# First expert layer of a vision tower: token weights spread one tile later on TensorE, second products four tiles behind

## What was changed

The spread product leaves `hidden` and becomes a function of its own, called for tile n - 1 after the four products of tile n. The second products trail the hidden tiles by four instead of two. The calls that happen once per group move with them: the transposes of the token weights from k = 8 to 9 and out of the hidden part, those of the output from 5 to 6, ScalarE's copies from 2 to 4 and from 8 to 10, and VectorE's additions from 5 and 6 to 6 and 7.

```diff
                 for p in range(2):
                     ins = nc.tensor.matmul(PS[:, 2 + ba, 0:GW], m.w3[:, p, k * P:(k + 1) * P], W16[:, 0, tok], start=(p == 0), stop=(p == 1))
                 ins.then_inc(m.b, 1)
+
+            def spread_weights(gi, k):
+
+                n = gi * HT + k
+                ba, tok = n % 2, slice(gi * GW, (gi + 1) * GW)
                 if n >= 2:
                     pe.wait_ge(m.h, n - 1)
                 if k == 0:
...
-            LATE = 2
+            LATE = 4
             pe.wait_ge(m.ws, 1)
             pe.wait_ge(m.xw, GT + 2)
             spread(0)
@@ -1106,12 +1111,14 @@
                 gi, k = n // HT, n % HT
                 if gi < GT:
                     hidden(gi, k)
-                    if k == 8 and gi + 1 < GT:
-                        spread(gi + 1)
+                if 0 < n <= GT * HT:
+                    spread_weights((n - 1) // HT, (n - 1) % HT)
+                if k == 9 and gi + 1 < GT:
+                    spread(gi + 1)
                 g2, k2 = (n - LATE) // HT, (n - LATE) % HT
                 if n >= LATE and (k2 % 2 == 1 or k2 == HT - 1):
                     second(g2, k2 // 2)
-                if k == 5 and gi:
+                if k == 6 and 0 < gi < GT:
                     back(gi - 1)
             back(GT - 1)
 
@@ -1135,9 +1142,9 @@
...
-                if k == 2 and gi:
+                if k == 4 and gi:
                     keep(gi - 1)
-                if k == 8 and gi + 1 < GT:
+                if k == 10 and gi + 1 < GT:
                     spread(gi + 1)
             keep(GT - 1)
 
@@ -1176,8 +1183,8 @@
                 if n + 1 < GT * HT:
                     gate(n + 1)
                 weigh(n)
-                if gi and k in (5, 6):
-                    add(gi - 1, k - 5)
+                if gi and k in (6, 7):
+                    add(gi - 1, k - 6)
```

## What the kernel has to compute

```python
HID = int(8 / 3 * 64)          # 170
weights = jnp.sum(tp[..., None] * jax.nn.one_hot(ti, NE, dtype=flat.dtype), axis=1)
out = jnp.zeros_like(flat)
for e in range(NE):            # NE = 8
    hh = jax.nn.silu(flat @ w1[e].T) * (flat @ w3[e].T)
    out = out + weights[:, e:e + 1] * (hh @ w2[e].T)
return x + out.reshape(Bx, Tx, Cx)
```

## Where the time went without the edit

| | |
|---|---|
| median of three runs | 3193.27 us (3191.56 to 3198.94) |
| profiled execution | 3196.86 us, span 3194.6 us |
| first and last spread product of the stage | 2237.9 and 2644.1 us |
| granted TensorE clock, 2237 to 2340 us | 0.97 of full speed |
| granted TensorE clock, 2340 to 2645 us | 1.00 |
| busy in 2340 to 2440 us | TensorE 84.88, VectorE 62.96, ScalarE 38.09 us |

### Its profile

The page is one execution under the profiler, slowest core; times in us unless marked ns, Lnnn a source line. Parts: engine busy times, 40 slices in busy tenths (PEclk is TensorE's granted clock), DMA queues, the critical chain, the costliest instruction groups (busy, mean ns, idle before and its releaser), DMA issues.

```text
span 3194.6 us, 50390 instructions
## 1 busy us (share of the span) xinstructions
PE 2563.1 (80%) x19151; PEld 1133.7 (35%) x19151; DVE 1976.1 (62%) x3649; ACT 1463.5 (46%) x2768; POOL 350.1 (11%) x358
## 2 busy tenths in 40 slices
PE   4279999999999569999999999996888884642350
PEld 1044444444443333444444443334333332221240
DVE  7646555555554676888878887514666668872014
ACT  3144555555555624667766877543333333021110
POOL 5300000000000030000000000000800000413426
PEclk9659999999999757999977999755999996855685
DMA  1300000000000000000000000000000000000213
GB/s 53 93 1 1 1 1 1 1 1 1 1 1 1 1 32 1 2 2 2 2 2 2 2 2 2 2 1 1 1 1 1 1 1 26 0 0 9 49 38 45
DMA packets 49561, 30.46 MB, mean 10 GB/s; under 512 B 43886, under 2 KB 45596, under 8 KB 48956
## 3 DMA queue, kind: packets, MB, share of 16 engines
q1 hardware_dynamic: 44332, 21.05, 2.6%
q0 software_dynamic: 5008, 6.40, 1.1%
HBM read 16.25 MB, written 12.13 MB: 9 GB/s over the span
## 4 chain that ended last, share of the span: by engine, by line
PE 67%; DVE 14%; POOL 6%; issue 6%; ACT 4%; DMA 1%; SPq 1%; POOLq 0%; DVEq 0%; ACTq 0%; PEldq 0%
PE PS L679 10%; PE PS L1989 9%; PE PS L1967 9%; PE PS L643 8%; PE PS L1977 7%; PE PS L662 7%; PE PS L1089 3%; DVE A L866 2%; POOL A L2108 2%; ACT A L1137 2%; POOL XN L1718 2%; DVE A L1160 2%; POOL expert_rows L1712 2%; PE PS L1067 2%; PE PS L665 2%
## 5 line engine op out<-in xcount | busy, mean ns | idle before, releaser
L866 DVE TENSOR_REDUCE A<-PS 128x2 f32<-128x512 f32 (+1 forms) x1156 | 717.5, 671 | 210.7 <-PE PS L662 101.2
L782 ACT ACTIVATE A<-PS 128x512 f32<-128x512 f32 (+1 forms) x1220 | 616.2, 543 | 306.3 <-PE PS L643 183.1
L2293 DVE TENSOR_REDUCE A<-PS 128x1 f32<-128x384 f32 x726 | 398.8, 556 | 331.3 <-PE PS L1977 314.6
L2090 ACT ACTIVATE A<-PS,A 128x384 f32<-128x384 f32 x726 | 417.4, 581 | 351.5 <-PE PS L1967 330.1
L662 PE MATMUL PS<-A 48*128 48x256 f16 (+1 forms) x2312 | 488.7, 296 | 11.1 <-DVE A L866 7.4
L643 PE MATMUL PS<-A 50*128 50x256 f16 (+2 forms) x2440 | 460.8, 278 | 5.6 <-ACT A L782 4.0
L679 PE MATMUL PS<-A 128*17 128x256 f32 (+2 forms) x4880 | 383.1, 387 | 0.0
L1977 PE MATMUL PS<-A 128*128 128x384 f16 x1452 | 354.5, 328 | 1.4 <-ACT A L353 0.7
L1967 PE MATMUL PS<-A 128*128 128x384 f16 x1452 | 355.4, 329 | 0.0
L1989 PE MATMUL PS<-A,XN 128*64 128x384 f32 x1452 | 324.2, 513 | 0.0
L643 PEld LDWEIGHTS PS<-A 50*128 50x128 f16 x2440 | 186.5, 98 | 270.2 <-ACT A L782 190.6
(11 more groups left out here) (370 smaller groups left out, 2549.5 us busy)
## 6 DMA issues: line engine op xcount, KB each, us to landing
expert_rows<-zeros POOLq DMA_DIRECT2D x1, 3072.0 KB, 15.6
A<-expert_rows SPq DMA_DIRECT2D x4, 768.0 KB, 9.1
expert_outputs<-A SPq DMA_DIRECT2D x8, 320.0 KB
tokens_scratch<-A SPq DMA_DIRECT2D x1, 2048.0 KB, 6.7
A<-A SPq DMA_DIRECT2D x128, 1.0 KB
H<-tokens_scratch SPq DMA_DIRECT2D x2, 992.0 KB
A<-in_xpad SPq DMA_DIRECT2D x1, 1584.0 KB, 8.6
A<-in_f_w SPq DMA_DIRECT2D x2, 704.0 KB, 4.8
```

Source lines behind the costliest of these rows:

```text
L782: nc.scalar.activation(PB[:, t % SLOTS, 2 * y:2 * y + 2, lo:hi], s_[:, :, lo:hi], ACT.Exp, scale=1.0 / SS).then_inc(b_ex, 1)
L866: nc.vector.tensor_reduce(MXB[:, m % 2, k:k + 2, kb], s_[:, :, 0:w], AX.X, ALU.max).then_inc(b_s1f, 1)
L2090: nc.scalar.activation(PT[:, n % PTS, :], PS[:, n % 3, 0:GW], ACT.Exp, scale=msc[:, 3:4]).then_inc(a_ex, 1)
L2293: nc.vector.tensor_reduce(MX[:, gi % 2, u, jj:jj + 1], PS[:, 3 + n % 3, 0:GW], AX.X, ALU.max).then_inc(a_s1f, 1)
```

## A guess before measuring

With the waits gone, TensorE was taken to bound the first expert layer at 15.0 us per group of eleven tiles. The gain of 78 - 19 - 4 = 55 us gave 3138 us, 3117 to 3163 in 8 of 10 cases.

## On the chip

Faster: a run takes 1.7% less time than it did.

The changed kernel took 3143.91 us (median of four runs, 3130.18 to 3153.95) against 3196.11 us before (four runs): a ratio of 0.9831, 95% interval 0.9806 to 0.9855. Run again beside the experiments it took 3136.51 us against 3200.03 us, 0.9797 (0.9771 to 0.9823). It is faster by about 2%. The traced execution is the shortest of its four, which is why the spans differ by more (66.7 us) than these medians (52.2 us).

The account below looks back on a forecast made before the run.

Parts of the forecast that it names:

- The wait in front of the spread product is removed, worth 78 us.: First expert layer, TensorE before the spread product: 102 waits on VectorE's second multiplication vanish, each worth 0.76 us, 78 us together.
- The second products don't wait, since they ask for tiles four back.: First expert layer, TensorE's second products: asking for tiles four back, they incur no wait; no loss was counted.
- TensorE then sets the pace, 15.0 us for a group of eleven tiles.: First expert layer: TensorE needs 15.0 us per group, VectorE about 12.2 and two additions, so VectorE doesn't take over.
- The transposes for the next group wait for an addition, 0.9 us in each of 21 groups, 19 us.: Behind tile 8's spread product: transposes wait for VectorE's second addition, moved behind tile 7's multiplication; 19 us lost.
- The copy of a group's output delays its first second product, 4 us.: First second product of each group, behind the output copy: may lose 0.2 us more each time, 4 us together.
- The other side that was named: Waits merely move to transposes, output copy and first multiplication's buffers: 3.9 us per group against 3.6 freed, near 3201 us; no separate chance.

## Looking back

### Why the prediction was right

The main cause: in the kernel before, TensorE's queue stood still for about 0.76 us in most pairs of tiles, in front of the product that spreads the token weights. That product writes a PSUM bank which VectorE's multiplication of two tiles back still had to read, and it started 0.61 us after the start of that multiplication. One tile later the multiplication is over in time: in one pair of the kernel after it began at 2423.09 us, and the spread product at 2424.31, 1.22 us behind it. The stretch from the first to the last spread product fell from 406.2 to 341.6 us (342.2 in a second trace). With the spread product put back on its own tile, and all else of the change kept, it was 404.1 us and the kernel took 3195.4 us against 3200.0 us before.

Point by point:

- *The wait in front of the spread product is removed, worth 78 us.* Right in kind, a little small. The whole stretch of before lists 61.0 us of idle TensorE in 108 such waits; each cost 0.17 us more than is listed (0.59 listed, 0.76 between the possible and the real start, in the pair of 2423.00 us), which makes 79.4 us if all are alike. The forecast had counted 102 waits, in 400 us of the 406. With every wait gone, as in the kernel with the transposes of the next group's token weights one tile later still, the stretch was 322.7 us: 83.5 us less than before. About 3 us of the other 4 were no part of the forecast and are no waits: 1.7 us because the stretch before had a longer start at the lower clock, and 1.45 us because it held one tile's products and one pair of second products more (estimates from the traces). The last microsecond stays open.
- *The second products don't wait, since they ask for tiles four back.* Right, and needed: with the spread product moved alone and the trail left at two tiles, the second products waited 109 times for the multiplication that had held up the spread product, 0.50 us a time, and the kernel took 3166.7 us, about half the gain. The longer trail alone gave 0.9986 of the time before (0.9969 to 1.0002). With one half the stretch was 2 us shorter and with the other 31 us, which don't add up to 64.6: each half leaves TensorE waiting for the same VectorE instruction, at a different product.
- *TensorE then sets the pace, 15.0 us for a group of eleven tiles.* Right: 14.84 us without waits, and VectorE was busy for 79% of that stretch (255.03 of 322.70 us).
- *The transposes for the next group wait for an addition, 0.9 us in each of 21 groups, 19 us.* Right: 0.95 us in 20 groups in the trace, and with these transposes one tile later they cost nothing, the kernel falling from 3136.5 to 3117.0 us.
- *The copy of a group's output delays its first second product, 4 us.* This was wrong, and it is the term that the forecast had too much: behind the copy at 2428.08 us that product began 0.26 us after the spread product (2428.54 to 2428.80), as in a pair without a copy. Nothing was lost, and no wait for that copy is listed at the second products of the stage.

So the forecast gain of 55 us (78 - 19 - 4) stands against 64.6 and 64.0 us in the stretches of the two traces. It was 9.6 us too small against the first: 4 us for a copy that cost nothing, 1.4 us for six waits that were not counted, and some 4 us that were mostly no waits. The forecast of 3138 us lies between the medians of the two sets of runs, 3143.9 and 3136.5. That it lies so close is partly luck: executions of one kernel differ by up to 24 us here, for a reason that stays open, and this is more than the error of the sum. The other side that was named, waits that merely move and cost as much as was freed, showed up only as the 19 us at the transposes.

### What to carry to other kernels

An engine that works its queue in order loses more to a wait than the one instruction: look at the distance from the earliest possible start to the real one, and at everything queued behind it. When an operation is moved later to clear a wait, check each other operation in the queue that asks for the same producer, because moving one of two only carries the wait to the other (half the gain here); and recount the calls that come once per group, since a call that moved along with its consumer can meet a producer that moved too (19 us here, gone with one tile more).

### What the runs showed of the hardware

Two second products (fp32, 128 x 64 weights, 384 columns each) that write the two halves of a PSUM bank's partitions take as long as one. In the kernel with the later transposes, from the spread product ahead of them to the product behind them it is 1.06 us with both of a pair (2436.43 to 2437.49) and 1.05 us with the single one at a group's end (2443.37 to 2444.42). The Trainium skill, "TensorEngine Tiling (Array Packing)", section "Performance Considerations", names weights of at most 64 columns as the case for two column tiles side by side; the trace agrees.

Listed busy time hid how much there was to gain. Before the change TensorE was listed busy for 345.23 of 406.20 us, which leaves 61.0 us; but 83.5 us could be taken out of the stretch, nearly all of it waits. The Trainium skill, "Perfetto Trace Analysis", section "Identifying the Most-Contended Engine", warns that the busy share of matmuls is not a good measure of how close TensorE is to its limit, because pipelined instructions look smaller in the trace. The traces agree that the share misleads, but here a product looks longer and not smaller: in the kernel with the later transposes a spread product is listed with 0.33 us, and the next product starts 0.16 us behind it (2438.15 and 2438.31). So the listed end of a product covers a part of the wait behind it.
